# Softmax row sums moved from ScalarE's accumulator into a 65th column of the attention value products

## The chip, the cores and the metric

The kernel runs on one Trainium2 chip, on 8 cores, each with its own 256 tokens. The metric is the device time of the slowest core in microseconds (us); less is better. TensorE (PE, with its weight loads PEld), VectorE (DVE), ScalarE (ACT), GpSimd (POOL) and SyncE (SP) each run their own instruction stream in order. They wait for one another through semaphores.

## The reference

Four layers with residuals and layer norms, all float32: a gated delta-rule attention, a small feed-forward net, a second attention, and a mixture of 8 experts with the top 2 taken. The change is in the second attention:

```python
scores = einsum('bhtd,bhsd->bhts', q, k) * scale + bias        # 16 heads of 64, causal
w = softmax(scores, axis=-1)
out = einsum('bhts,bhsd->bhtd', w, v)                          # then @ Wp + bp
x = x + layernorm(out)
```

## The kernel before

A core's 256 tokens are two groups g of 128 (one per partition). In group 0 a row sees 128 keys, in group 1 it sees 256, so a product over keys is one block for g = 0 and two blocks (b = 0, 1) for g = 1. The order of work on each engine is written out by hand.

The 16 heads go in 8 pairs j, and a pair passes through these steps:

- `score_two` (PE, L680): scores of pairs j and j+1 into a PSUM bank each.
- `finish` (DVE, L1524): adds the bias, writes to `probs` (the profile calls the tile yk_yq), and takes the row minimum of the negated scores. Four `probs` buffers take turns.
- `exps` (ACT, L1163): two exponentials in place, one per head, each with `accum_out=sums[g][...]`, the sum of the row. Each is followed in the profile by an instruction that reads the accumulator.
- `turn` (PE, L691): transposes of the exponentials into a bank `P{g}{j}`.
- `keep` (ACT, L1172): copies that bank to `PT` (profile: T_tiles).
- `values(g, h)` (PE, L704): for h = 0, 1, eight heads by 64 columns of `AV` (profile: D) into one bank `pv{g}{h}`. float32 matmuls are two instructions each, so this is 16 instructions in group 0 and 32 in group 1.
- `normalise(g, h)` (DVE, L1535 and L1539): the reciprocal of 8 sums, then one 128x512 multiply from the bank to `AO` (profile: M_tiles).
- `attn_turn` (PE, L340) transposes `AO` by halves, ACT copies it (L958), `attn_out` (PE, L717 and L722) projects it, and the residual with its norms follows on DVE and ACT.

Around these stand the projections `queries_keys` (PE, L656), `attn_values` (PE, L663, copied to `AV` by DVE and ACT), and between the last pairs of group 1 already the norm, `moe_norm` and `moe_logits` of group 0's experts.

PSUM has 8 banks. `Banks.take` hands them out in rotation, in the order of PE's program, and PE waits before a write until the last user of that bank is done. `AV` lies in a region of D that the first attention holds as `T64` until its last chunk (`u3`) is computed. On POOL the second attention has one instruction, the mask of `bias` (L946), the last of POOL's stream:

```python
keep_state(2)
pool.wait_ge(in_bias, 16)
nc.gpsimd.affine_select(bias[:, :, PART:TOKENS], ...).then_inc(bias_masked, 1)
```

At the time of `u3` the first attention's end runs on DVE and ACT: `roots` (ACT, L1099 and L1101) and `scale_heads` (DVE, L1430: Z times rms, both inputs in SBUF, one for each of four chunks).

Of the kernel before, what the change touches and what calls it, by code (L numbers as in the profile page):

```python
# [127 lines left out]
def heads_of(ap, d=DK):  # L128
    return ap.rearrange("p (n d) -> p n d", d=d)


def sandwich(nc, ins, out):
    with ExitStack() as ctx:
        def sb(name, shape):
            return ctx.enter_context(nc.sbuf_tensor(name, shape, F32))

        def sem(name):
            return ctx.enter_context(nc.semaphore(name))
# [49 lines left out]

        chunk_tiles, D_tile, BK_tile = (sb(n, [PART, 6144]) for n in ("chunk_tiles", "D", "BK"))
        T_tiles, M_tiles = sb("T_tiles", [PART, 4 * HEADS * PART]), sb("M_tiles", [PART, 2 * HEADS * PART])  # L190
# [27 lines left out]
        hidden = [part_of(T_tiles, (2 + g) * HEADS * PART, TILES, PART) for g in range(2)]  # L218
        qT, kT, AV = ([part_of(D_tile, (2 * n + g) * 8 * PART, 8, PART) for g in range(2)] for n in range(3))
        probs = [part_of(yk_yq, i * 2 * TOKENS, 2, TOKENS) for i in range(AHEAD)]  # L220
# [3 lines left out]
        least = [sb(f"least{i}", [PART, 2]) for i in range(AHEAD)]  # L224
        sums, recip = ([sb(f"{n}{g}", [PART, AHEADS]) for g in range(2)] for n in ("sums", "recip"))
        PT = part_of(T_tiles, 0, AHEADS, TOKENS)
# [31 lines left out]
        ffn_prep, w2_scaled, bias_row, f_normed = sem("ffn_prep"), sem("w2_scaled"), sem("bias_row"), sem("f_normed")  # L258
        bias_masked = sem("bias_masked")
        a_normed, scored, exped, recips = sem("a_normed"), sem("scored"), sem("exped"), sem("recips")  # L260
# [6 lines left out]
        def head(n):  # L267
            return slice(n * DK, (n + 1) * DK)
# [54 lines left out]
        with nc.Block() as block:  # L323
            @block.tensor
            def _(pe):
# [368 lines left out]

                def values(g, h):
                    ps = begin(f"pv{g}{h}")
                    for b in range(g + 1):
                        pe.wait_ge(*banks.used_at(f"av{b}{h}"))
                    for n in range(8):
                        m = 8 * h + n  # L700
                        if n % 4 < 2:
                            pe.wait_ge(*banks.used_at(f"P{g}{2 * (m // 4) + m % 2}"))
                        for b in range(g + 1):
                            last = nc.tensor.matmul(ps[:, head(n)], PT[:, m, b * PART:(b + 1) * PART],  # L704
                                                    AV[b][:].rearrange("p j n -> p (j n)")[:, head(m)],
                                                    start=(b == 0), stop=(b == g))
                    last.then_inc(banks.filled(f"pv{g}{h}"), 1)

                def attn_turn(g):
                    for i in range(2):  # L710
                        pe.wait_ge(*banks.used_at(f"pv{g}{i}"))
                        transposed(f"oT{g}{i}", AO[g][:, half(i)], 4)
# [62 lines left out]
                score_two(0, 6)  # L775
                queries_keys(1, 0)
                turn(0, 4)
                turn(0, 5)
                values(0, 0)
                queries_keys(1, 1)  # L780
                turn(0, 6)
                turn(0, 7)
                values(0, 1)
                attn_values(1)

                score_two(1, 0)
# [66 lines left out]
            def _(pool):  # L853
# [96 lines left out]
            def _(act):  # L950
# [205 lines left out]
                def attn_values(g):  # L1156
                    evacuate(f"av{g}1", four(AV[g][:, 4:8, :]))

                def exps(g, j):
                    act.wait_ge(scored, PAIRS * g + j + 1)  # L1160
                    for e in range(2):
                        piece = probs[j % AHEAD][:, e, 0:(g + 1) * PART]
                        last = nc.scalar.activation(piece, piece, ACT.Exp, scale=-1.0, bias=least[j % AHEAD][:, e:e + 1],  # L1163
                                                    accum_out=sums[g][:, pair(j).start + 2 * e:pair(j).start + 2 * e + 1])
                    last.then_inc(exped, 1)

                def keep(g, j):
                    if g == 1 and j == 0:
                        act.wait_ge(*banks.filled_at("pv01"))
# [92 lines left out]
            def _(dve):  # L1262
# [247 lines left out]
                def attn_values(g):  # L1510
                    keep(f"av{g}0", AV[g][:, 0:4, :])

# [18 lines left out]

                def normalise(g, h):
                    dve.wait_ge(exped, PAIRS * g + 4 * h + 4)
                    heads = slice(8 * h, 8 * h + 8)
                    nc.vector.reciprocal(recip[g][:, heads], sums[g][:, heads]).then_inc(recips, 1)  # L1535
                    name = f"pv{g}{h}"
                    dve.wait_ge(recips, 2 * g + h + 1)
                    dve.wait_ge(*banks.filled_at(name))
                    nc.vector.tensor_tensor(heads_of(AO[g][:, half(h)]), heads_of(banks.tile(name)[:]),  # L1539
                                            recip[g][:, heads].unsqueeze(2).to_broadcast([PART, 8, AD]), ALU.mult  # L1540
                                            ).then_inc(banks.used(name), 1)
# [91 lines left out]
                keys(1, 0)  # L1633
                normalise(0, 0)
                keys(1, 1)
                normalise(0, 1)
                attn_values(1)

                for j in range(AHEAD):
# [95 lines left out]
```

## Time and profile before

| | |
|---|---|
| Median of 3 runs | 171.07 us (170.45 to 171.35) |
| The profiled execution's own time | 170.9 us |
| Its span on the slowest core (core 4) | 169.0 us |
| Spans of the 8 cores | 166.6 to 169.0 us |
| PE, DVE, ACT, POOL busy | 76%, 59%, 52%, 26% of the span |

The profile is of core 4. Its span runs from the first to the last instruction. A timeline row gives start, duration, engine, line, operation, output and inputs with shapes, and the idle time before it with what ended that. A chain row gives start, duration and what held the chain that ended last.

### The profile page before, as it was taken

Reading aid. Unit: us, or ns where it says so; the run is one execution under the profiler, and the core shown is the slowest. Engines: PE = TensorE matmul, PEld = TensorE weight load, DVE = VectorE, ACT = ScalarE, POOL = GpSimd, SP = SyncE. Lnnn points to the kernel's source line nnn. Section 1 sums busy time; section 2 is a strip of 40 time slices with the busy share of each in tenths; the row PEclk is TensorE's granted clock in tenths of the full one; section 3 lists DMA queues with packets and bytes.
Section 4 is the critical chain, followed back from the end, with each engine's and each line's share of the span. In section 5 each row is a group of like instructions: output and inputs, shape, how many; then the busy total and the mean of one; then the engine's idle time right before and its main releaser. Section 6 shows DMA issues by size and latency. Waiting matters only on the chain.

```text
span 169.0 us, 4313 instructions; the slowest of 8 cores (166.6 to 169.0 us)
## 1 busy us (share of the span) xinstructions
PE 129.2 (76%) x1714; PEld 97.3 (58%) x1714; DVE 99.5 (59%) x296; ACT 88.3 (52%) x267; POOL 43.6 (26%) x40
## 2 busy tenths in 40 slices
PE   0590693998699599999628968988998969996920
PEld 0470551532165599897617967957977858973300
DVE  3368698999999522447961151376355354616883
ACT  3345459996125764225652549189616968422201
POOL 7100549999940994600000000000000000000000
PEclk9999569999789879999995699999999999999585
DMA  4998999703700000000000000000000000000000
GB/s 91 218 289 298 296 299 304 250 6 121 255 0 0 8 4 4 0 4 4 0 0 4 0 0 2 4 2 0 4 0 0 0 4 2 0 0 0 4 16 16
DMA packets 5415, 10.59 MB, mean 63 GB/s; under 512 B 1098, under 2 KB 3732, under 8 KB 5268
## 3 DMA queue, kind: packets, MB, share of 16 engines
q1 hardware_dynamic: 5396, 10.32, 20.3%
q8 instruction: 14, 0.23, 0.6%
q14 instruction: 5, 0.04, 0.1%
HBM read 10.19 MB, written 0.13 MB: 61 GB/s over the span
## 4 chain that ended last, share of the span: by engine, by line
PE 46%; DVE 32%; ACT 12%; issue 6%; DMA 2%; DVEq 0%; ACTq 0%
PE psum L515 8%; PE psum L704 6%; DVE psum L1357 5%; DVE D L1353 5%; PE psum L427 4%; PE psum L656 4%; ACT yk_yq L1163 3%; DVE yk_yq L1289 3%; PE psum L639 2%; PE psum L722 2%; PE psum L534 2%; PE psum L627 2%; DVE mixed L1586 2%; DMA x_res<-in_x 2%; DVE yk_yq L1524 2%
## 5 line engine op out<-in xcount | busy, mean ns | idle before, releaser
L427 PE MATMUL psum<-M_tiles,xnT_pad 128*64 128x512 f32 x64 | 16.4, 640 | 5.3 <-POOL M_tiles L891 2.9
L1163 ACT ACTIVATE yk_yq<-yk_yq,least 128x128 f32<-128x128 f32 (+1 forms) x32 | 14.2, 445 | 4.6 <-DVEq L1530 4.5
L1524 DVE CUSTOM_DVE_ANT_0 yk_yq<-psum,BK 128x128 f32<-128x128 f32 (+1 forms) x32 | 10.2, 355 | 5.0 <-PE psum L680 2.7
L427 PEld LDWEIGHTS psum<-M_tiles,xnT_pad 128*64 128x64 f32 x64 | 4.3, 139 | 13.0 <-issue 9.5
L1357 DVE TENSOR_TENSOR psum<-psum,D 128x31 f32<-128x31 f32 (+15 forms) x31 | 10.8, 349 | 1.1
L704 PE MATMUL psum<-D,T_tiles 128*128 128x64 f32 x96 | 11.2, 274 | 0.0
L1353 DVE TENSOR_TENSOR D<-D,psum 128x31 f32<-128x31 f32 (+15 forms) x31 | 10.5, 338 | 1.1
L704 PEld LDWEIGHTS psum<-D,T_tiles 128*128 128x128 f32 x96 | 11.0, 192 | 0.0
L515 PE MATMUL psum<-V,D 64*64 64x64 f32 x256 | 9.6, 227 | 0.0
L958 ACT ACTIVATE M_tiles<-psum 128x512 f32<-128x512 f32 x7 | 4.0, 592 | 10.5 <-PE psum L534 6.8
L891 POOL TENSOR_TENSOR M_tiles<-M_tiles,wqkv 128x1024 f32<-128x1024 f32 x4 | 9.3, 2365 | 0.3 <-POOLq L885 0.3
L656 PE MATMUL psum<-xnT_pad,wqkv 128*128 128x128 f32 x64 | 8.2, 280 | 1.2 <-ACT xnT_pad L958 1.2
L515 PEld LDWEIGHTS psum<-V,D 64*64 64x64 f32 x256 | 8.7, 141 | 0.2
L691 PE MATMUL psum<-ident,yk_yq 128*128 128x128 f32 x48 | 7.0, 276 | 2.0 <-ACT yk_yq L1163 2.0
L656 PEld LDWEIGHTS psum<-xnT_pad,wqkv 128*128 128x128 f32 x64 | 7.5, 192 | 1.7 <-ACT xnT_pad L958 1.5
L392 PE MATMUL psum<-yk_yq 64*32 64x64 f32 x128 | 3.9, 311 | 5.7 <-ACT yk_yq L997 5.7
L680 PE MATMUL psum<-D 64*128 64x128 f32 x96 | 7.0, 285 | 1.1 <-DVE D L1505 1.1
L1172 ACT ACTIVATE T_tiles<-psum 128x256 f32<-128x256 f32 (+1 forms) x16 | 7.2, 477 | 0.5 <-PE psum L691 0.5
L680 PEld LDWEIGHTS psum<-D 64*128 64x128 f32 x96 | 5.8, 187 | 2.7 <-DVE D L1505 1.3
L1505 DVE COPY D<-psum 128x512 f32<-128x512 f32 x6 | 4.1, 690 | 5.6 <-PE psum L656 5.3
L691 PEld LDWEIGHTS psum<-ident,yk_yq 128*128 128x128 f32 x48 | 5.4, 143 | 3.3 <-issue 3.2
L1143 ACT ACTIVATE T_tiles<-psum,ffn_shift,ffn_cols 128x128 f32<-128x128 f32 x16 | 6.0, 463 | 2.4 <-PE psum L627 2.4
(225 smaller groups left out, 307.3 us busy)
## 6 DMA issues: line engine op xcount, KB each, us to landing
M_tiles<-in_v_taps SPq DMA_DIRECT2D x1, 2048.0 KB, 11.8
BK<-in_distance_rows SPq DMA_DIRECT2D x1, 2048.0 KB, 21.3
wqkv<-in_wv SPq DMA_DIRECT2D x1, 512.0 KB, 6.0
wz<-in_wz SPq DMA_DIRECT2D x1, 512.0 KB, 13.8
win_rep<-in_win_rep SPq DMA_DIRECT2D x1, 512.0 KB
w_out<-in_wout_rep SPq DMA_DIRECT2D x1, 512.0 KB
wout<-in_wout SPq DMA_DIRECT2D x1, 512.0 KB, 14.5
BK<-in_wp SPq DMA_DIRECT2D x1, 512.0 KB, 15.5
```

The source lines that it names most:

```text
L427: last = nc.tensor.matmul(banks.tile(f"v{C}")[side(s), :], xnT_pad[:, C * SP + tap:(C + 1) * SP + tap], by_half(wv_taps[:, tap, :], s), st ...
L515: last = nc.tensor.matmul(ps(s)[:, own(n, r)], weights(s, n, r), right[side(s), own(n, r)], start=first and (n, r) == OWN_ORDER[0], stop=l ...
L656: last = nc.tensor.matmul(ps[:, j * PART:(j + 1) * PART], w[:, c:c + PART], axT[g][:], start=True, stop=True)
L680: last = nc.tensor.matmul(banks.tile(f"s{g}{i}")[:, c:c + PART], qT[g][at, tile, :], kT[b][at, tile, :], start=True, stop=True)
L691: last = nc.tensor.transpose(ps[:, e * TOKENS + b * PART:e * TOKENS + (b + 1) * PART], probs[j % AHEAD][:, e, c], ident[:])
L704: last = nc.tensor.matmul(ps[:, head(n)], PT[:, m, b * PART:(b + 1) * PART], AV[b][:].rearrange("p j n -> p (j n)")[:, head(m)], start=(b ...
L891: nc.gpsimd.tensor_tensor(wv_taps[:, tap, :], wv_taps[:, tap, :], wqkv[:, 2 * KEYS:], ALU.mult).then_inc(v_scaled, 1)
L1163: last = nc.scalar.activation(piece, piece, ACT.Exp, scale=-1.0, bias=least[j % AHEAD][:, e:e + 1], accum_out=sums[g][:, pair(j).start + 2 ...
L1172: nc.scalar.activation(PT[:, pair(j), cols], banks.tile(f"P{g}{j}")[:] .rearrange("p (e n) -> p e n", e=2)[:, :, cols], ACT.Copy).then_inc ...
L1353: nc.vector.tensor_tensor(part, B_ch[:, r, r + 1:CH].unsqueeze(1).to_broadcast(size), T_ch[:, 0:r + 1, r].unsqueeze(2).to_broadcast(size), ...
L1357: nc.vector.tensor_tensor(below, below, part, ALU.subtract).then_inc(T_steps, 1)
L1524: last = nc.vector.tensor_tensor_reduce(probs[j % AHEAD][:, e, 0:cols], banks.tile(name)[:, e * TOKENS:e * TOKENS + cols], bias[:, pair(j) ...
```

## The change

The value tile `AV` gets a 65th column of ones for each head, so that a value product gives the sum of the row's exponentials beside its 64 outputs. The exponentials lose `accum_out`. Four heads (260 columns) go to a bank instead of eight (512), so `values` and `normalise` run four times per group with half the work each, at places in PE's and DVE's order that are partly earlier. The reciprocal now reads the sums from PSUM. POOL writes the ones ahead of the mask of `bias`, after a wait for `u3` to be copied, since `AV` now reaches to column 6176 of D. `AV` is copied out of PSUM into rows of 65.

```diff
-        qT, kT, AV = (... range(3))
+        qT, kT = (... range(2))
+        AV = [part_of(D_tile, 4096 + g * AHEADS * (AD + 1), AHEADS, AD + 1) for g in range(2)]
...
-                def values(g, h):
-                    ps = begin(f"pv{g}{h}")
+                def values(g, k):
+                    ps = begin(f"pv{g}{k}")
+                    pe.wait_ge(ones_made, 2)
                     for b in range(g + 1):
-                        pe.wait_ge(*banks.used_at(f"av{b}{h}"))
-                    for n in range(8):
-                        m = 8 * h + n
-                        if n % 4 < 2:
-                            pe.wait_ge(*banks.used_at(f"P{g}{2 * (m // 4) + m % 2}"))
+                        pe.wait_ge(*banks.used_at(f"av{b}{k // 2}"))
+                    for j in (2 * k, 2 * k + 1):
+                        pe.wait_ge(*banks.used_at(f"P{g}{j}"))
+                    for n in range(4):
+                        m = 4 * k + n
                         for b in range(g + 1):
-                            last = nc.tensor.matmul(ps[:, head(n)], PT[:, m, b * PART:(b + 1) * PART], ...
+                            last = nc.tensor.matmul(ps[:, n * (AD + 1):(n + 1) * (AD + 1)], PT[:, m, b * PART:(b + 1) * PART],
+                                                    AV[b][:, m, :], start=(b == 0), stop=(b == g))
...  # PE order, group 1
                 score_two(1, 6)
+                values(1, 0)
                 turn(1, 4)
                 turn(1, 5)
                 moe_norm(0)
-                values(1, 0)
+                values(1, 1)
                 moe_logits(0)
                 turn(1, 6)
                 turn(1, 7)
-                values(1, 1)
+                values(1, 2)
+                values(1, 3)
...  # POOL
                 keep_state(2)
+                pool.wait_ge(*banks.used_at("u3"))
+                for g in range(2):
+                    nc.gpsimd.memset(AV[g][:, :, AD:AD + 1], 1.0).then_inc(ones_made, 1)
                 pool.wait_ge(in_bias, 16)
...  # ACT
-                        last = nc.scalar.activation(piece, piece, ACT.Exp, scale=-1.0, bias=least[j % AHEAD][:, e:e + 1],
-                                                    accum_out=sums[g][:, ...])
+                        last = nc.scalar.activation(piece, piece, ACT.Exp, scale=-1.0, bias=least[j % AHEAD][:, e:e + 1])
...  # DVE
-                def normalise(g, h):
-                    dve.wait_ge(exped, PAIRS * g + 4 * h + 4)
-                    heads = slice(8 * h, 8 * h + 8)
-                    nc.vector.reciprocal(recip[g][:, heads], sums[g][:, heads]).then_inc(recips, 1)
+                def normalise(g, k):
+                    dve.wait_ge(*banks.filled_at(name))
+                    heads = slice(4 * k, 4 * k + 4)
+                    products = heads_of(banks.tile(name)[:, 0:4 * (AD + 1)], AD + 1)
+                    nc.vector.reciprocal(recip[g][:, heads], products[:, :, AD]).then_inc(recips, 1)
+                    dve.wait_ge(recips, 4 * g + k + 1)
+                    nc.vector.tensor_tensor(heads_of(AO[g][...]), products[:, :, 0:AD],
+                                            recip[g][:, heads].unsqueeze(2).to_broadcast([PART, 4, AD]), ALU.mult)
...  # DVE order, group 1
                 finish(1, 6)
+                normalise(1, 0)
                 finish(1, 7)
+                normalise(1, 1)
                 moe_top(0)
-                normalise(1, 0)
+                normalise(1, 2)
+                normalise(1, 3)
                 moe_probs(0)
                 moe_ranks(0)
-                normalise(1, 1)
```

In group 0, PE has `values(0, 0)` after `queries_keys(1, 0)`, `values(0, 1)` after `turn(0, 5)`, `values(0, 2)` after `turn(0, 7)` and `values(0, 3)` after `attn_values(1)`. DVE has `normalise(0, 0)` and `(0, 1)` ahead of `keys(1, 1)`, then `(0, 2)`, `attn_values(1)` and `(0, 3)`, and after them `finish(1, 0)`.

## Rows read from the trace of the kernel before

**Rows 1.** The page: busy time, and the granted TensorE clock in 40 slices.

```profile
PE 129.2 (76%) x1714; PEld 97.3 (58%) x1714; DVE 99.5 (59%) x296; ACT 88.3 (52%) x267; POOL 43.6 (26%) x40
...
PEclk9999569999789879999995699999999999999585
```

**Rows 2.** The view of the cores, the slowest one.

```profile
core 4: 169.0 us, clock 0.914
```

**Rows 3.** The chain that ended last, second attention (start, us, what).

```profile
110.58 1.65 ACT yk_yq L1163 x8
...
115.77 0.88 ACT yk_yq L1163 x4
...
116.86 2.05 PE psum L656 x16
...
128.86 2.14 ACT yk_yq L1163 x8
...
139.97 0.33 PE psum L340
140.30 3.64 PE psum L704 x32
...
145.28 3.53 PE psum L704 x32
...
148.90 0.70 DVE M_tiles L1539
```

**Rows 4.** Timeline of ACT, 137.9 to 142 us.

```profile
137.94 0.51 ACT L1163 ACTIVATE yk_yq<-yk_yq,least 128x256 f32<-128x256 f32 x1 [1.09 <-DVEq L1530]
138.36 0.19 ACT L1163 ACTIVATION_READ_ACCUMULATOR yk_yq<-yk_yq,least 128x1 f32 x1
138.45 0.49 ACT L1163 ACTIVATE yk_yq<-yk_yq,least 128x256 f32<-128x256 f32 x1
...
141.69 0.57 ACT L1172 ACTIVATE T_tiles<-psum 128x512 f32<-128x512 f32 x1
```

**Rows 5.** Groups by line and shape, 100 to 152 us (busy us, mean ns, idle before).

```profile
L1163 ACT ACTIVATION_READ_ACCUMULATOR yk_yq<-yk_yq,least 128x1 f32 x32 | 6.0, 189 | 0.0
...
L1524 DVE CUSTOM_DVE_ANT_0 yk_yq<-psum,BK 128x256 f32<-128x256 f32 x16 | 6.2, 423 | 3.5 <-PE psum L680 2.3 <-DVE least L1524 1.0 <-DVE x_res L1441 0.3
```

**Rows 6.** Timeline of DVE, `normalise(1, 0)` and the first and last of `moe_ranks(0)`.

```profile
144.73 0.19 DVE L1535 RECIPROCAL recip<-sums 128x8 f32<-128x8 f32 x1
144.96 0.69 DVE L1539 TENSOR_TENSOR M_tiles<-psum,recip 128x512 f32<-128x512 f32 x1
145.56 0.21 DVE L1565 TENSOR_TENSOR above<-prob 128x64 f32<-128x64 f32 x1
...
146.92 0.23 DVE L1573 TENSOR_SCALAR gates<-chosen,row_sum 128x8 f32<-128x8 f32 x1
```

**Rows 7.** Timelines of POOL, DVE and ACT, 54 to 80 us.

```profile
54.94 1.28 DVE L1372 SCALAR_TENSOR_TENSOR T_tiles<-chunk_tiles,of_chunk,T_tiles 128x1024 f32<-128x1024 f32 x1
...
55.05 2.29 POOL L937 TENSOR_TENSOR D<-T_tiles,chunk_tiles 128x512 f32<-128x512 f32 x1 [6.78 <-DVE chunk_tiles L1369]
...
58.52 1.25 POOL L937 TENSOR_TENSOR D<-T_tiles,chunk_tiles 128x512 f32<-128x512 f32 x1
...
70.00 2.00 POOL L946 TENSOR_SCALAR_AFFINE_SELECT BK<-BK 128x2048 f32<-128x2048 f32 x1
...
77.98 0.60 ACT L958 ACTIVATE V<-psum 128x512 f32<-128x512 f32 x1 [0.81 <-PE psum L515]
...
79.04 1.29 DVE L1430 TENSOR_TENSOR Z<-Z,rms 128x512 f32<-128x512 f32 x2 [0.87 <-ACT rms L1101]
```

**Rows 8.** The chain that ended last, 66 to 92 us, `scale_heads(2)` and `(3)`.

```profile
84.72 1.28 DVE Z L1430 x2
```

**Rows 9.** Timeline of PE: matmuls after the clock fell, and the gap in group 1.

```profile
91.67 2.13 PE L627 MATMUL psum<-xnT_pad,win_rep 128*128 128x128 f32 x9
...
139.18 0.63 PE L691 MATMUL psum<-ident,yk_yq 128*128 128x128 f32 x4 [1.38 <-ACT yk_yq L1163]
```

More of the change, by code:

```diff
@@ L187, in sandwich @@
             sb(n, [PART, LANES]) for n in ("head64", "tail64", "tail_first", "span_decay", "head_out"))
-        chunk_tiles, D_tile, BK_tile = (sb(n, [PART, 6144]) for n in ("chunk_tiles", "D", "BK"))
+        chunk_tiles, D_tile, BK_tile = (sb(n, [PART, size]) for n, size in (("chunk_tiles", 6144), ("D", 6176), ("BK", 6144)))
         T_tiles, M_tiles = sb("T_tiles", [PART, 4 * HEADS * PART]), sb("M_tiles", [PART, 2 * HEADS * PART])
@@ L218, in sandwich @@
         hidden = [part_of(T_tiles, (2 + g) * HEADS * PART, TILES, PART) for g in range(2)]
-        qT, kT, AV = ([part_of(D_tile, (2 * n + g) * 8 * PART, 8, PART) for g in range(2)] for n in range(3))
+        qT, kT = ([part_of(D_tile, (2 * n + g) * 8 * PART, 8, PART) for g in range(2)] for n in range(2))
+        AV = [part_of(D_tile, 4096 + g * AHEADS * (AD + 1), AHEADS, AD + 1) for g in range(2)]
         probs = [part_of(yk_yq, i * 2 * TOKENS, 2, TOKENS) for i in range(AHEAD)]
@@ L224, in sandwich @@
         least = [sb(f"least{i}", [PART, 2]) for i in range(AHEAD)]
-        sums, recip = ([sb(f"{n}{g}", [PART, AHEADS]) for g in range(2)] for n in ("sums", "recip"))
+        recip = [sb(f"recip{g}", [PART, AHEADS]) for g in range(2)]
         PT = part_of(T_tiles, 0, AHEADS, TOKENS)
@@ L693, in turn @@
                     last.then_inc(banks.filled(f"P{g}{j}"), 1)
-                def values(g, h):
-                    ps = begin(f"pv{g}{h}")
+                def values(g, k):
+                    ps = begin(f"pv{g}{k}")
+                    pe.wait_ge(ones_made, 2)
                     for b in range(g + 1):
-                        pe.wait_ge(*banks.used_at(f"av{b}{h}"))
-                    for n in range(8):
-                        m = 8 * h + n
-                        if n % 4 < 2:
-                            pe.wait_ge(*banks.used_at(f"P{g}{2 * (m // 4) + m % 2}"))
+                        pe.wait_ge(*banks.used_at(f"av{b}{k // 2}"))
[3 more added lines that the diff above has]
+                        m = 4 * k + n
                         for b in range(g + 1):
[L704 to L707, printed above, removed]
+                            last = nc.tensor.matmul(ps[:, n * (AD + 1):(n + 1) * (AD + 1)], PT[:, m, b * PART:(b + 1) * PART],
+                                                    AV[b][:, m, :], start=(b == 0), stop=(b == g))
+                    last.then_inc(banks.filled(f"pv{g}{k}"), 1)
                 def attn_turn(g):
                     for i in range(2):
-                        pe.wait_ge(*banks.used_at(f"pv{g}{i}"))
+                        pe.wait_ge(*banks.used_at(f"pv{g}{2 * i}"))
+                        pe.wait_ge(*banks.used_at(f"pv{g}{2 * i + 1}"))
                         transposed(f"oT{g}{i}", AO[g][:, half(i)], 4)
@@ L776, in _ @@
                 queries_keys(1, 0)
+                values(0, 0)
                 turn(0, 4)
                 turn(0, 5)
-                values(0, 0)
+                values(0, 1)
                 queries_keys(1, 1)
@@ L782, in _ @@
                 turn(0, 7)
-                values(0, 1)
+                values(0, 2)
                 attn_values(1)
+                values(0, 3)
                 score_two(1, 0)
@@ L1156, in attn_values @@
                 def attn_values(g):
-                    evacuate(f"av{g}1", four(AV[g][:, 4:8, :]))
+                    act.wait_ge(*banks.filled_at(f"av{g}1"))
+                    nc.scalar.activation(AV[g][:, 8:16, 0:AD], heads_of(banks.tile(f"av{g}1")), ACT.Copy).then_inc(banks.used(f"av{g}1"), 1)
                 def exps(g, j):
@@ L1162, in exps @@
                         piece = probs[j % AHEAD][:, e, 0:(g + 1) * PART]
-                        last = nc.scalar.activation(piece, piece, ACT.Exp, scale=-1.0, bias=least[j % AHEAD][:, e:e + 1],
-                                                    accum_out=sums[g][:, pair(j).start + 2 * e:pair(j).start + 2 * e + 1])
+                        last = nc.scalar.activation(piece, piece, ACT.Exp, scale=-1.0, bias=least[j % AHEAD][:, e:e + 1])
                     last.then_inc(exped, 1)
@@ L1168, in keep @@
                     if g == 1 and j == 0:
-                        act.wait_ge(*banks.filled_at("pv01"))
+                        act.wait_ge(*banks.filled_at("pv03"))
                     act.wait_ge(*banks.filled_at(f"P{g}{j}"))
@@ L1510, in attn_values @@
                 def attn_values(g):
-                    keep(f"av{g}0", AV[g][:, 0:4, :])
+                    dve.wait_ge(*banks.filled_at(f"av{g}0"))
+                    nc.vector.tensor_copy(AV[g][:, 0:8, 0:AD], heads_of(banks.tile(f"av{g}0"))).then_inc(banks.used(f"av{g}0"), 1)
                 def finish(g, j):
@@ L1530, in finish @@
                     dve.sem_inc(scored)
-                def normalise(g, h):
-                    dve.wait_ge(exped, PAIRS * g + 4 * h + 4)
-                    heads = slice(8 * h, 8 * h + 8)
-                    nc.vector.reciprocal(recip[g][:, heads], sums[g][:, heads]).then_inc(recips, 1)
-                    name = f"pv{g}{h}"
-                    dve.wait_ge(recips, 2 * g + h + 1)
-                    dve.wait_ge(*banks.filled_at(name))
-                    nc.vector.tensor_tensor(heads_of(AO[g][:, half(h)]), heads_of(banks.tile(name)[:]),
-                                            recip[g][:, heads].unsqueeze(2).to_broadcast([PART, 8, AD]), ALU.mult
+                def normalise(g, k):
+                    name = f"pv{g}{k}"
+                    dve.wait_ge(*banks.filled_at(name))
+                    heads = slice(4 * k, 4 * k + 4)
+                    products = heads_of(banks.tile(name)[:, 0:4 * (AD + 1)], AD + 1)
+                    nc.vector.reciprocal(recip[g][:, heads], products[:, :, AD]).then_inc(recips, 1)
+                    dve.wait_ge(recips, 4 * g + k + 1)
+                    nc.vector.tensor_tensor(heads_of(AO[g][:, 4 * k * AD:(4 * k + 4) * AD]), products[:, :, 0:AD],
+                                            recip[g][:, heads].unsqueeze(2).to_broadcast([PART, 4, AD]), ALU.mult
                                             ).then_inc(banks.used(name), 1)
@@ L1634, in _ @@
                 normalise(0, 0)
+                normalise(0, 1)
                 keys(1, 1)
-                normalise(0, 1)
+                normalise(0, 2)
                 attn_values(1)
+                normalise(0, 3)
                 for j in range(AHEAD):
```

2 lines of the change are left out of this document (1 added, 1 removed).

## The prediction, made before the changed kernel was seen

> **What bounds the kernel now.** I read the page first. PE is the busiest engine at 76% and no engine is full [rows 1], so the busy shares do not name a bound and the change must be priced where the chain of waits passes. The view of the cores gives core 4 as the slowest [rows 2]; all numbers are its own. Its profiled execution took 170.9 us for a span of 169.0 us, so 1.9 us lie around the span, and it is 0.17 us under the median of 171.07 us.
>
> The chain through the second attention changes hands [rows 3]. From 110.58 to 116.86 us it is ACT and DVE: three pairs of exponentials lie on it. From 116.86 us it is PE without a gap until group 1's scores. At 128.86 us it is ACT again, later the norm of group 0 and a pair at 137.94 us [rows 4]. From 139.97 us it is PE: the transpose for the experts, `values(1, 0)` 3.64 us, then logits and turns, `values(1, 1)` 3.53 us from 145.28 us, and the last multiply at 148.90 us [rows 3]. A second place matters, because the change adds a wait to POOL's stream: around 79 us the chain is DVE's `scale_heads` (L1430), which starts as soon as ACT's roots are done [rows 7].
>
> **The accumulator reads.** 32 reads go, 6.0 us busy at 189 ns [rows 5]. They overlap their neighbours: the exponential starts at 137.94, its read at 138.36, the next exponential at 138.45 us [rows 4]. An ACTIVATE runs 0.49 to 0.51 us, and on this engine the next starts about 0.1 us before its predecessor's end, so without the read the next starts where the read did. A read costs 0.09 us in line, a pair of heads 0.18 us, all 32 together 2.9 us of ACT. Only the pairs on the chain count:
> - 110.58 us, two pairs [rows 3]: the second waits for DVE's `finish(0, 1)`, so the first pair's gain is half lost: 0.27 us.
> - 115.77 us, one pair: 0.18 us.
> - 128.86 us, two pairs and more, paced by DVE's `finish`: 0.18 us once.
> - 137.94 us, one pair: 0.18 us.
>
> That makes 0.81 us at the start of `exps(1, 6)`, with nothing else moved.
>
> **The value products.** Their number stays. One takes 3.53 / 32 = 0.110 us [rows 3], while 16 matmuls of 128 columns (`queries_keys`) take 2.05 us, 0.128 us each. Twice the columns cost 0.018 us more, 0.0003 us a column, so the 65th is free. Upper bound for the odd row length of 65: the 128-column price, 0.018 x 64 on the chain = 1.2 us; lower bound 0. I take 0, as a 64-column product sits on a floor that is not its columns. The wider copies into `AV` keep their element count: 0.
>
> **The new place of `values(1, 0)`.** Half of it now stands ahead of `turn(1, 4)`, where PE waits 1.38 us [rows 9]. It needs pairs 0 and 1 kept, which is done. The second quarter is after `moe_norm(0)` and waits at its start for pair 3's `keep`, which before it needed only in its second half. That `keep` starts at 141.69 us [rows 4] behind `exps(1, 6)`. So a wait takes the place of the old one: 141.69 - 0.81 - 0.18 (`exps(1, 6)` itself) = 140.70, copied by 141.27, PE from 141.3 us after 1.5 us idle. Then 16 products 1.8, logits and turns as before (140.30 + 3.64 = 143.94 to 145.28, 1.35), and 32 products 3.55: 148.0 instead of 148.81 us. Gain so far 0.8 us.
>
> **The last normalise.** Before: 0.70 us for 128x512 [rows 3], its reciprocal long done. After: reciprocal to multiply 0.23 us [rows 6], then 128x256 from PSUM, for which `finish` with the same shape shows 0.42 us [rows 5]: 0.65 us. Gain 0.05 us.
>
> **What the new order queues behind a wait.** DVE's `finish(1, 0)` now stands behind `normalise(0, 3)`, whose bank is filled 1.1 us ahead of the first score of group 1; it takes 0.65 us: free. `moe_top(0)` stands behind `normalise(1, 1)`, which ends about 0.6 us after the second quarter, as the logits arrive: at most 0.3 us, and hidden by the 1.8 us of `values(1, 2)`. `moe_ranks(0)`, 145.56 to 147.15, 1.6 us [rows 6], stands behind the last normalise, and is covered by the transposes and projection on PE, some 3.1 us. The bank rotation shifts: I followed it name by name, and each bank's last user is done before its new taker except `pv10`, which wants pair 1's `keep`, needed anyway. Free.
>
> **POOL.** Before, the mask of `bias` ran 70.00 to 72.00 us [rows 7]. It is not needed until the first `finish`, just ahead of 110.58 us, so 9 us more cost it nothing. But POOL now waits for `u3`, copied at 77.98 + 0.60 = 78.58 us. With 0.1 us to wake and two small memsets the mask starts at about 78.8 and would end at 80.8 us. It reads SBUF, and at 79.04 us DVE starts L1430 with two inputs in SBUF, on the chain. What two such instructions do to each other is seen once [rows 7]: POOL's L937 starts 0.11 us after DVE's L1372, which has two SBUF inputs, and takes 2.29 us where the same instruction alone takes 1.25 us; DVE keeps its 1.28 us. The later one stood until 0.13 us before the other's end. Here POOL is the earlier. No row shows that order. Bounds: 0, if DVE is never held, and by the mirror of L937 80.8 - 0.13 - 79.04 = 1.63 us. I take 1.63, as the only row with such a meeting is one of full waiting. Should DVE win by chance, the mask slips between the two L1430 or in front of L1422 and holds that for about as long; so the order hardly saves it. From there the chain runs through DVE's in-order work and what waits for it up to the last `scale_heads` at 84.72 us [rows 8] and the norm behind it, so the whole delay reaches the end.
>
> The Trainium skill (SBUF — State Buffer, "Who interferes with whom") says that a VectorE instruction with two SBUF inputs contends with a GpSimd instruction that reads SBUF, and that issue order decides which one blocks. L937 agrees for one order; for the other the page would give the full stop that I took from the mirror.
>
> **Sum.** -0.81 and the rest of the last stage, together -0.8; normalise -0.05; POOL +1.63: +0.8 us. Span 169.0 + 0.8 = 169.8, time of such an execution 171.7, against the median 171.07 + 0.8 = **171.85 us**.
>
> **Rivals.**
> - *DVE is not held by POOL* (0.33). For it: DVE kept its time when it met POOL. Against: it was the earlier one then. Time 171.07 - 0.85 = 170.2 us, 169.8 to 170.6; this is the other side, and it decides from a stop under 0.85 us.
> - *The hold is there and the attention's gain is not* (0.12): the stop for pair 3's `keep` is 0.8 us longer, or the 65-column rows cost up to 1.2 us. Time 171.07 + 1.63 + 0 to 1.2 = 172.7 to 173.9 us.
> - *The clock falls* (0.05). The 1.5 us hole before the second quarter follows a busy PE; before, a hole of 1.38 us [rows 9] in the same stretch left the clock at full [rows 1]. When it did fall, after the idle stretch near 87 us, matmuls of 128 columns took 2.13 / 9 = 0.24 us for 0.128 [rows 9]. Some 16 to 32 matmuls so: 2 to 4 us on top, 173.5 to 176 us.
> - *Forecast, the hold and the gain* (0.50): 171.4 to 172.4 us.
>
> **How the numbers follow.** A change under 0.5% (0.86 us, so 170.2 to 171.9) is what a measurement of this kernel can hardly tell from none. Two cases lie on its edges. The forecast has its middle at 171.85: 0.24 of its 0.50 above the edge, 0.26 within. The first rival has its middle at 170.2: with what else an idler ScalarE may give, 0.24 of its 0.33 below the edge, 0.09 within. The two slow rivals hold 0.17, all slower in themselves, but 0.03 of it would come without POOL's hold and then fall below the edge or within it. Faster 0.26, within 0.5% 0.36, slower 0.38. The range reaches down into the first rival and up into the second: 169.9 to 173.1 us; the forecast's own range is 171.4 to 172.4.
>
> **What would show it.** Right: no accumulator reads in the profile; the second exponential 0.40 to 0.42 us after the first; L704's successor at 0.110 us a product; the mask at 78.8 us, and DVE's first `scale_heads` starting or ending 1.6 us late while POOL's mask keeps 2.0 us; PE idle about 1.5 us before the second quarter of group 1's products. The stretch from `u3`'s copy to the last `attn_turn` would be 0.8 us longer, its second half 0.85 us shorter. Wrong: `scale_heads` still 0.46 us behind `u3`'s copy with 0.69 us each (then 170.2 us), or a product over 0.12 us.

## The result: 4.9% slower, and the profile after

The changed kernel takes 179.32 us (median of 5 executions, 179.18 to 179.33) against 171.07 us: ratio 1.0486, 95% interval 1.0442 to 1.0530. The forecast was 171.85 us, with a range of 169.9 to 173.1 us. The profiled execution took 179.18 us. The ratios in this document leave out executions in which a few cores, or one die, ran at a lower clock than the rest and so set the time alone. These are the page's busy times and granted clock, then the view of its slowest core, which answer to [rows 1] and [rows 2].

```profile
PE 137.7 (78%) x1714; PEld 106.6 (60%) x1714; DVE 102.8 (58%) x304; ACT 86.5 (49%) x235; POOL 43.8 (25%) x42
...
PEclk9998599998799579999675999999999995556965
```

```profile
core 0: 177.1 us, clock 0.854
```

ACT has 32 instructions less, as it should. PE has the same 1714 instructions and 8.5 us more busy time. The clock row says why: four low slices stand near its end, where [rows 1] had 9s.

First the stage that went as forecast. The chain in time order, around the roots and the first `scale_heads`, then the timelines of POOL and DVE there (they answer to [rows 7]):

```profile
78.86 0.60 ACT V L970
79.46 0.20 ACT rms L1111
79.68 0.22 ACT rms L1113
79.92 0.49 DVE Z L1442
80.41 1.68 issue
82.09 0.68 DVE Z L1442
```

```profile
79.52 0.17 POOL L956 MEMSET D<- 128x16 f32 x2 [8.60 <-ACT V L970]
79.62 2.00 POOL L958 TENSOR_SCALAR_AFFINE_SELECT BK<-BK 128x2048 f32<-128x2048 f32 x1
```

```profile
79.92 2.85 DVE L1442 TENSOR_TENSOR Z<-Z,rms 128x512 f32<-128x512 f32 x2 [0.87 <-ACT rms L1113]
```

POOL's mask starts 0.16 us after `u3` is copied (79.46 us) and keeps its 2.00 us. DVE's two multiplies, started 0.30 us later, need 2.85 us where they needed 1.29: a stop of 1.56 us (the chain has 1.68 us of "issue" there). The forecast had 1.63 us. All 8 cores have the same 2.85 us.

Now the second attention. The first fence is the chain from the exponentials of pair 6 on, the second PE's timeline over the same time, the third ACT's, the fourth the windows (length, busy times with counts of PE, PEld, DVE, ACT and POOL, then the granted clock):

```profile
142.25 0.91 ACT yk_yq L1176 x2
143.16 0.49 ACT T_tiles L1184
143.65 0.14 issue
143.79 1.97 PE psum L709 x16
145.76 0.20 PE psum L738 x2
145.96 1.80 PE psum L693 x8
147.76 6.72 PE psum L709 x32
154.48 1.87 PE psum L342 x8
156.35 0.72 PE psum L722 x2
157.07 3.73 PE psum L727 x16
```

```profile
141.59 0.27 PE L342 MATMUL psum<-ident,xn 128*128 128x128 f32 x1
143.79 1.97 PE L709 MATMUL psum<-D,T_tiles 128*128 128x65 f32 x16 [1.92 <-ACT T_tiles L1184]
```

```profile
142.25 0.91 ACT L1176 ACTIVATE yk_yq<-yk_yq,least 128x256 f32<-128x256 f32 x2 [0.75 <-DVEq L1543]
143.07 0.57 ACT L1184 ACTIVATE T_tiles<-psum 128x512 f32<-128x512 f32 x1
```

```profile
140.00:144.00 4.00, 2.08 (x19) 1.90 (x19) 2.65 (x14) 3.13 (x9) 0.00 (x0) 1.00 0.01 2
144.00:146.00 2.00, 2.00 (x19) 2.00 (x19) 0.18 (x1) 1.76 (x5) 0.00 (x0) 0.94 0.00 0
146.00:162.00 16.00, 16.00 (x68) 14.40 (x68) 3.72 (x16) 3.02 (x7) 0.00 (x0) 0.50 0.00 1
162.00:166.00 4.00, 3.74 (x12) 1.58 (x11) 3.44 (x13) 1.04 (x4) 0.00 (x0) 0.90 0.00 0
```

The wait that the prediction named is there. The second quarter stands behind pair 3's `keep`, which stands behind `exps(1, 6)` on ACT, which itself waits 0.75 us for DVE; PE is idle for 1.92 us. From `u3`'s copy to the end of this hole it is 143.79 - 79.46 = 64.33 us. The forecast gives 141.3 + 1.63 - 78.58 = 64.35 us. Up to here the sum holds on this core, and part of that is luck. The core that the forecast was built on spent some 7 us at the half clock between 88 and 96 us; core 0 of the changed kernel spends some 10 us there between 84 and 98 us. Core 4, with some 7 us like the old one, has 63.48 us for this stretch, 0.9 us under the forecast; the seven others, with some 10 us, have 64.1 to 64.3.

Then it fails. The first 16 products still take 1.97 us. About 2 us after the hole's end the granted clock falls from 1.00 to 0.50, that is from 2.4 to 1.2 GHz, and it stays there for 16 us although PE is busy in 16.00 of 16.00 us. 32 products take 6.72 us where 32 took 3.53 us at full clock [rows 3]. All 8 cores of the profiled execution have this hole (1.92 or 1.93 us) and this fall, which starts 1.0 to 2.0 us after the hole's end and lasts about 17 us.

### The profile page after: what moved, and what is told of

It reads as the page before. It is cut to its first block, busy times and chain, and to the rows that moved or that the text cites. A ratio compares the mean times of both kernels' runs of the same rounds, so it can differ in the third digit from the quotient of the medians.

```text
span 177.1 us, 4301 instructions; the slowest of 8 cores (174.5 to 177.1 us)
## 1 busy us (share of the span) xinstructions
PE 137.7 (78%) x1714; PEld 106.6 (60%) x1714; DVE 102.8 (58%) x304; ACT 86.5 (49%) x235; POOL 43.8 (25%) x42
## 4 chain that ended last, share of the span: by engine, by line
PE 47%; DVE 32%; ACT 10%; issue 7%; POOL 1%; DVEq 0%; POOLq 0%; ACTq 0%
PE psum L517 8%; PE psum L709 7%; DVE psum L1369 5%; DVE D L1365 5%; PE psum L429 4%; PE psum L658 3%; PE psum L727 3%; DVE yk_yq L1537 3%; DVE yk_yq L1301 3%; PE psum L641 2%; PE psum L629 2%; PE psum L536 2%; ACT yk_yq L1176 2%; DVE mixed L1599 2%; PE psum L693 2%
## 5 line engine op out<-in xcount | busy, mean ns | idle before, releaser
L429 PE MATMUL psum<-M_tiles,xnT_pad 128*64 128x512 f32 x64 | 16.9, 657 | 5.5 <-POOL M_tiles L900 3.2
L709 PE MATMUL psum<-D,T_tiles 128*128 128x65 f32 x96 | 14.9, 320 | 1.9 <-ACT T_tiles L1184 1.9
L709 PEld LDWEIGHTS psum<-D,T_tiles 128*128 128x128 f32 x96 | 14.6, 239 | 2.7 <-issue 2.6
L1176 ACT ACTIVATE yk_yq<-yk_yq,least 128x128 f32<-128x128 f32 (+1 forms) x32 | 12.8, 447 | 6.1 <-DVEq L1543 5.7
L517 PE MATMUL psum<-V,D 64*64 64x64 f32 x256 | 10.7, 243 | 0.0
L517 PEld LDWEIGHTS psum<-V,D 64*64 64x64 f32 x256 | 9.8, 156 | 0.2
L1550 DVE RECIPROCAL recip<-psum 128x4 f32<-128x4 f32 x8 | 1.5, 183 | 11.8 <-PE psum L709 11.5
L693 PE MATMUL psum<-ident,yk_yq 128*128 128x128 f32 x48 | 7.7, 300 | 0.4 <-ACT yk_yq L1176 0.4
L394 PEld LDWEIGHTS psum<-yk_yq 64*32 64x32 f32 x128 | 3.4, 169 | 6.4 <-issue 6.4
L608 PE MATMUL psum<-wout,HT 128*128 128x128 f32 x32 | 6.5, 390 | 0.8 <-ACT HT L1117 0.8
```

Source lines behind the costliest of these rows:

```text
L394: last = nc.tensor.matmul(slot((5, 6), n, C, quad(2 * s + b)), keys, right, start=True, stop=True)
L429: last = nc.tensor.matmul(banks.tile(f"v{C}")[side(s), :], xnT_pad[:, C * SP + tap:(C + 1) * SP + tap], by_half(wv_taps[:, tap, :], s), st ...
L517: last = nc.tensor.matmul(ps(s)[:, own(n, r)], weights(s, n, r), right[side(s), own(n, r)], start=first and (n, r) == OWN_ORDER[0], stop=l ...
L693: last = nc.tensor.transpose(ps[:, e * TOKENS + b * PART:e * TOKENS + (b + 1) * PART], probs[j % AHEAD][:, e, c], ident[:])
L709: last = nc.tensor.matmul(ps[:, n * (AD + 1):(n + 1) * (AD + 1)], PT[:, m, b * PART:(b + 1) * PART], AV[b][:, m, :], start=(b == 0), stop= ...
```

## Experiments

In what follows, a fallen core is one whose span is over 172.8 us; in e1, whose cores lie between 172.9 and 175.9 us, the line is less clear than elsewhere. The span tells that a core was slow, not where its clock fell: that is known only for the one execution of each kernel that has a trace. The changed kernel has 32 fallen of 40 (cores times executions), the kernel before 7 of 352, in 4 of 44 executions. Four of these 7 are one whole die in one execution. The traced execution of the kernel before has none.

The runs e1 to e4, e5 to e8 and e9 to e11 were made on three chips; the kernel before took 170.88, 170.91 and 171.32 us on them. "By the ratios" means that each kernel was taken against the kernel before on its own chip.

**Fill the hole (e2_fill_hole).** To the changed kernel, products into the hole:

```diff
                     ps = begin(f"pv{g}{k}")
+                    if (g, k) == (1, 1):
+                        for _ in range(8):
+                            nc.tensor.matmul(ps[:, 0:AD + 1], PT[:, 0, 0:PART], AV[0][:, 0, :], start=True, stop=True)
```

> The changed kernel with 16 matmul instructions more, ahead of the wait for pair 3 in the second quarter of group 1: 8 products of 65 columns into the bank that the real ones then overwrite. They add work and take no wait away. Theory A: PE's hole shrinks from 1.92 to about 0.2 us, the granted clock stays full from 140 to 155 us, and the 5 to 6 us that the value products, the transposes and the projection lost come back: 173 to 174.5 us. Rival B (the clock falls in that stretch for another reason, as the amount of work or the shape of the products): no gain, 179 us or more.

Measured: 173.0 us, ratio to before 1.0121 [1.0087, 1.0155], 4 of 32 fallen. The four executions took 172.59, 172.69, 173.31 and 181.85 us; the fallen cores are the four of one die in the last, which has no trace (their mean clock is 0.78 to 0.80, against 0.85 to 0.89 in the changed kernel's fallen cores). PE's timeline and windows on its slowest core:

```profile
141.65 1.90 PE L703 MATMUL psum<-D,T_tiles 128*128 128x65 f32 x16
143.74 1.97 PE L712 MATMUL psum<-D,T_tiles 128*128 128x65 f32 x16 [0.19 <-ACT T_tiles L1187]
...
146.65 3.69 PE L712 MATMUL psum<-D,T_tiles 128*128 128x65 f32 x32
```

```profile
142.00:146.00 4.00, 3.81 (x35) 3.70 (x35) 1.62 (x10) 3.44 (x8) 0.00 (x0) 1.00 0.01 2
146.00:154.00 8.00, 7.66 (x67) 7.16 (x66) 3.21 (x14) 2.38 (x5) 0.00 (x0) 1.00 0.01 2
```

The real products start at the same time, 143.74 us, and the clock stays at full through the products and the projection, on all 8 cores of this execution. 16 instructions that compute nothing useful make the kernel 6.3 us faster (3.65% by the ratios). So the hole's idle time was not what cost; the clock behind it was. What is left over the kernel before, 1.2% or 2.1 us, is near what the hold (the stop of DVE by POOL's mask) costs in e5 and e9 below, less what the rest of the change gains in e6.

**A hole in the kernel before (e3_hole_in_before).** `values(1, 0)` waits at its start for all four of its pairs:

```diff
                     ps = begin(f"pv{g}{h}")
+                    if (g, h) == (1, 0):
+                        for j in range(4):
+                            pe.wait_ge(*banks.used_at(f"P{g}{j}"))
```

> The kernel before with one wait more: its first eight-head value product of group 1 waits at its start for all four pairs to be kept, not for two of them half way. Nothing of the change is in it. Theory A: PE waits about 2.1 us from 140.3 to 142.4 us, the clock falls behind it, and the kernel takes 1.9 us for the wait plus some 4 to 5 us for the clock: 176 to 178 us. Rival B: only the wait, 173 us.

Measured: 183.13 us, ratio 1.0722 [1.0686, 1.0757], 32 of 32 cores fallen. PE's timeline on its slowest core:

```profile
138.99 0.63 PE L691 MATMUL psum<-ident,yk_yq 128*128 128x128 f32 x4 [1.39 <-ACT yk_yq L1166]
...
142.32 7.06 PE L707 MATMUL psum<-D,T_tiles 128*128 128x64 f32 x32 [2.22 <-ACT T_tiles L1175]
...
151.31 6.93 PE L707 MATMUL psum<-D,T_tiles 128*128 128x64 f32 x32
```

Without a 65th column, a memset or a moved mask, the added hole of 2.22 us brings the fall. It does not stand alone: the old hole of 1.39 us is still there just ahead of it, which the changed kernel fills with its first quarter. So this run shows that holes of PE are enough for the fall, not that one hole of some length is. The direction of the result was expected, its size not: 12.2 us for 2.22 us of waiting. Here all 64 instructions of the products ran at the half clock.

**The mask first (e1_mask_first).** To the changed kernel, POOL's mask back ahead of the wait for `u3`:

```diff
                 keep_state(2)
+                pool.wait_ge(in_bias, 16)
+                nc.gpsimd.affine_select(bias[:, :, PART:TOKENS], ...).then_inc(bias_masked, 1)
                 pool.wait_ge(*banks.used_at("u3"))
                 for g in range(2):
                     nc.gpsimd.memset(AV[g][:, :, AD:AD + 1], 1.0).then_inc(ones_made, 1)
-                pool.wait_ge(in_bias, 16)
-                nc.gpsimd.affine_select(bias[:, :, PART:TOKENS], ...).then_inc(bias_masked, 1)
```

> The changed kernel with POOL's mask of the bias ahead of the wait for u3 and of the two memsets, where it stood before; all else as changed. Theory A (two separate costs: POOL's mask holds DVE's scale_heads for 1.56 us, and a hole of 1.92 us on PE before the second quarter of group 1's value products lets the clock fall): scale_heads back to 1.29 us for two, so 1.6 us off or more if the low clock near 90 us gets shorter too, 176.5 to 177.7 us against 179.3; the clock still falls behind the hole. Rival B (the long low clock at 146 to 163 us comes from the upset at 80 us): the second fall goes too, under 173 us.

Measured: 177.41 us, ratio 1.0380 [1.0351, 1.0410], 32 of 32 fallen. DVE's multiplies are back to their time:

```profile
79.08 1.29 DVE L1442 TENSOR_TENSOR Z<-Z,rms 128x512 f32<-128x512 f32 x2 [0.88 <-ACT rms L1113]
```

That is 1.9 us off (1.8 by the ratios), for a stop of 1.56 us. The hole of 1.92 us and the fall behind it are there on all 8 traced cores: the fall does not need the hold.

**The mask late, in the kernel before (e5_mask_late_in_before).**

```diff
                 keep_state(2)
+                pool.wait_ge(*banks.used_at("u3"))
                 pool.wait_ge(in_bias, 16)
```

> The kernel before with one wait more on POOL: its mask of the bias waits for u3 to be copied, as in the changed kernel, but writes no ones. Nothing else of the change. Theory A: the mask meets scale_heads, DVE's two L1430 take 2.8 us for 1.29, and the longer idle of PE adds to the low clock near 85 to 95 us: 1.6 to 2.5 us on top of 170.9. Rival (the memsets into DVE's tile, not the mask, do it): no change.

Measured: 173.02 us, ratio 1.0132 [1.0086, 1.0178], no core of 32 fallen. POOL's and DVE's timelines:

```profile
79.57 2.00 POOL L947 TENSOR_SCALAR_AFFINE_SELECT BK<-BK 128x2048 f32<-128x2048 f32 x1 [8.68 <-ACT V L959]
```

```profile
79.88 2.83 DVE L1431 TENSOR_TENSOR Z<-Z,rms 128x512 f32<-128x512 f32 x2 [0.88 <-ACT rms L1102]
```

One moved wait holds DVE for 1.54 us and costs 2.2 us of the whole.

**The reads alone (e4_no_reads_alone).** The kernel before without `accum_out`; `sums` is set once to a constant, so the softmax row sums are left out of the computation.

```diff
-  ... bias=least[j % AHEAD][:, e:e + 1], accum_out=sums[g][...])
+  ... bias=least[j % AHEAD][:, e:e + 1])
```

> The kernel before without accum_out on the exponentials and nothing else of the change: the 32 accumulator reads are gone, and the sums are set to 128 once at the start, so the row sums are left out of the computation. My sum for the reads was 0.8 us at the start of the last pairs, less what PE then hides. Theory: 170.2 to 170.7 us against 171.1. Rival: an idler chain opens a longer hole on PE or moves the clock, and it is no faster: 171 us or more.

Measured: ratio 0.9969 [0.9929, 1.0009], but 6 of 80 fallen, one in each of 6 of 10 executions, so that the plain median is 177.73 us. In ACT's timeline two exponentials take 0.91 us, as in the changed kernel:

```profile
138.09 0.91 ACT L1165 ACTIVATE yk_yq<-yk_yq,least 128x256 f32<-128x256 f32 x2 [1.09 <-DVEq L1531]
```

The interval, -1.2 to +0.2 us, holds the 0.81 us of the forecast, and does not prove it. The hole ahead of `turn(1, 5)` is 1.19 to 1.20 us here. So in 6 of its 10 executions the kernel without the reads took 177 us or more, against 4 of 44 in the kernel before, although its ratio is below 1. Where these six cores fell is not traced.

**Mask first, and the order of `values(1, 0)` undone (e6_mask_and_order).** PE again runs the turns of pairs 4 and 5 and `moe_norm(0)` first, then both quarters; DVE's `normalise(1, 0)` moves behind `finish(1, 7)`.

```diff
                 score_two(1, 6)
-                values(1, 0)
                 turn(1, 4)
                 turn(1, 5)
                 moe_norm(0)
+                values(1, 0)
                 values(1, 1)
```

> The changed kernel with the mask first and with the first quarter of group 1's value products back behind the experts' norm, where the eight-head product stood, and DVE's second finish ahead of the first normalise again. The 65th column, the quarters and the missing reads stay. Theory A: no hole over 1.6 us on PE in that stretch, clock full, so the bare gain of the reads and the shorter normalise: 170.0 to 170.6 us against 170.9. Rival (the quarters themselves cost): 171.5 us or more.

Measured: ratio 0.9947 [0.9918, 0.9975], but 13 of 104 fallen, in 9 of 13 executions, so that the plain median is 178.58 us. The hole is 1.20 or 1.21 us on the 8 cores of the traced execution, and none of them fell.

**That order alone, mask late (e7_order_only).** To the changed kernel, the order edits of e6 without its edit on POOL; on DVE these are:

```diff
                 finish(1, 6)
-                normalise(1, 0)
                 finish(1, 7)
+                normalise(1, 0)
```

> The changed kernel with only the order of the value products undone, as in the kernel with mask and order; POOL's mask still late. Theory A: the clock stays full from 140 to 155 us and the hold with its low clock near 85 us stays: 1.6 to 2.5 us over the kernel with both undone, 172 to 173 us. Rival (the fall at 145 us needs only the upset at 80 us): 177 us or more.

Measured: 181.84 us, 39 of 48 fallen. No ratio is given, as five of the six executions have cores of both kinds. The expected 172 to 173 us were missed by far: undoing the order did not keep the clock up while the mask was late. The same hole on two cores of one execution, first core 0, then core 3:

```profile
139.77 0.63 PE L693 MATMUL psum<-ident,yk_yq 128*128 128x128 f32 x4 [1.21 <-ACT yk_yq L1176]
140.56 0.33 PE L342 MATMUL psum<-ident,xn 128*128 128x128 f32 x1 [0.16 <-DVE xn L125]
140.88 6.51 PE L709 MATMUL psum<-D,T_tiles 128*128 128x65 f32 x32
```

```profile
137.50 0.63 PE L693 MATMUL psum<-ident,yk_yq 128*128 128x128 f32 x4 [1.21 <-ACT yk_yq L1176]
138.29 0.33 PE L342 MATMUL psum<-ident,xn 128*128 128x128 f32 x1 [0.16 <-DVE xn L125]
138.60 3.91 PE L709 MATMUL psum<-D,T_tiles 128*128 128x65 f32 x32
```

One falls, the other doesn't. So the length of the hole alone does not decide. The two cores differ well ahead of it. Their windows from 82 to 86 us, core 0 first:

```profile
82.00:86.00 4.00, 3.22 (x18) 3.02 (x17) 3.79 (x7) 3.01 (x7) 0.00 (x0) 0.68 0.00 0
```

```profile
82.00:86.00 4.00, 2.41 (x20) 2.07 (x19) 3.72 (x8) 1.93 (x6) 0.00 (x0) 1.00 0.00 0
```

Both had the same stop of DVE, but core 0 had a stretch at the half clock here, beside the one near 90 us that both have. This sorts all 8 cores of the execution: 0, 1, 2, 4 and 7 have the earlier stretch and fell, 3, 5 and 6 do not and did not fall. It is no rule for other kernels. In e5 seven cores of eight have it, with a hole of 1.38 us, and none fell; in e1 no core has it, and all fell behind 1.92 us.

**That hole filled (e10_order_and_fill).** To e7, five products of the identity ahead of `turn(1, 5)`'s wait:

```diff
                     ps = begin(f"P{g}{j}")
+                    if (g, j) == (1, 5):
+                        for _ in range(5):
+                            nc.tensor.matmul(ps[:, 0:AD + 1], ident[:], ident[:, 0:AD + 1], start=True, stop=True)
```

> The kernel with TensorE's order undone and a late mask, in which 39 of 48 cores fell behind a hole of 1.21 us, with five products of 128 by 65 of the identity (10 instructions, about 1.1 to 1.2 us by those of e2_fill_hole) put into that hole, after TensorE has its bank for turn(1,5). They leave the output as it is. If the hole is what lets the clock fall, no more than 1 core in 20 falls and the time is 171 to 172.5 us. If the fall comes from what went before (the longer stretch at a low clock near 85 to 98 us), it stays as common and the median is 181 to 182.

Measured: 173.13 us, ratio 1.0128 [1.0091, 1.0165], 0 of 32 fallen; the time is 0.6 us above the expected 171 to 172.5. Everything ahead of the hole is as in e7, the late mask too, and all 8 traced cores have the earlier low stretch. The hole is necessary for the fall here as well, and the rival (the low clock of 85 to 98 us as its cause) is out as a sufficient one.

**Half the filling (e11_half_fill).** To e2:

```diff
-                        for _ in range(8):
+                        for _ in range(4):
```

> The changed kernel with half of the filling: 4 products (8 instructions, about 0.95 us) in the hole of 1.92 us, which leaves about 0.97 us idle with the mask late. If a hole must be longer than some 1.2 us for the clock to fall, no core falls and the time is 173 us as with all 8. If what counts is the idle time over a stretch together with what came before, some cores fall; if nearly all fall, the time is 179 to 180 us.

Measured: 179.85 us, ratio 1.0500 [1.0432, 1.0568], 27 of 32 fallen. PE's timeline on core 4:

```profile
142.02 1.00 PE L703 MATMUL psum<-D,T_tiles 128*128 128x65 f32 x8
144.11 2.13 PE L712 MATMUL psum<-D,T_tiles 128*128 128x65 f32 x16 [1.08 <-ACT T_tiles L1187]
```

All 8 traced cores fell behind this hole. Core 1, which by its span of 171.1 us counts as not fallen, was back at full clock after 3.4 us:

```profile
146.00:150.00 4.00, 4.00 (x29) 4.00 (x27) 0.61 (x2) 0.98 (x2) 0.00 (x0) 0.73 0.00 0
```

The others stayed at half for about 17 us. So 1.08 us of idle time in this place was enough, while 1.38 us a little earlier in the kernel before [rows 9] brought no fall on any of its 8 traced cores. This expectation's first branch (nothing under some 1.2 us) is refuted.

**Take the cause of the hole away (e8_keeps_earlier).** Mask first, and on ACT pair 3's `keep`, with the copy of the experts' norm, no longer behind `exps(1, 6)`:

```diff
                 keep(1, 2)
-                exps(1, 6)
                 keep(1, 3)
+                keep_norm("mT", 0)
+                exps(1, 6)
                 exps(1, 7)
                 keep(1, 4)
-                keep_norm("mT", 0)
```

> The changed kernel with the mask first and, on ScalarE, pair 3's keep and the copy of the experts' transposed norm ahead of the exponentials of pair 6, in the 0.75 us in which ScalarE waited for DVE; PE's order as changed. Theory A: the second quarter follows the transpose without a hole, PE's early quarter now fills the old wait of 1.38 us, the clock stays full: 1 to 1.5 us less than the kernel with mask and order, 168.7 to 169.6 us, faster than both. Rival (the wait moves to the exponentials of pairs 6 and 7): 170 us or more.

Measured: 169.46 us, ratio 0.9914 [0.9891, 0.9937], 0 of 48 fallen: 0.9% under the kernel before. PE's timeline at the place of the old hole:

```profile
139.23 0.27 PE L342 MATMUL psum<-ident,xn 128*128 128x128 f32 x1
139.78 1.97 PE L709 MATMUL psum<-D,T_tiles 128*128 128x65 f32 x16 [0.27 <-ACT T_tiles L1184]
```

**The same with the mask late (e9_keeps_mask_late).** To the changed kernel, the edit on ACT alone. Against e8 that is:

```diff
-                pool.wait_ge(in_bias, 16)
-                nc.gpsimd.affine_select(bias[:, :, PART:TOKENS], ...).then_inc(bias_masked, 1)
                 pool.wait_ge(*banks.used_at("u3"))
                 for g in range(2):
                     nc.gpsimd.memset(AV[g][:, :, AD:AD + 1], 1.0).then_inc(ones_made, 1)
+                pool.wait_ge(in_bias, 16)
+                nc.gpsimd.affine_select(bias[:, :, PART:TOKENS], ...).then_inc(bias_masked, 1)
```

> The kernel with the keeps earlier, with POOL's mask put back behind its wait for u3. No hole of 1.9 us is left ahead of turn(1,5) here, so this prices the hold of DVE by POOL alone: if the two causes add, the time is 169.5 us plus the 1.6 to 2.1 us that the hold cost (1.9 between the changed kernel and mask first, 2.1 in the kernel before), so 171.1 to 171.6, and no core's clock falls behind 141 us. The rival: a late mask makes a fall more likely even without a long hole, as it seemed to do with the order undone (39 of 48 cores against 13 of 104); then several cores fall and the median is over 175.

Measured: 172.41 us, ratio 1.0072 [1.0038, 1.0105], 0 of 80 fallen. The two causes are separate, but the hold is dearer than expected: 1.0072 / 0.9914 is 1.6%, 2.7 us. Part of it is PE's clock. Windows of e8, then of e9, on the slowest core of each:

```profile
82.00:86.00 4.00, 2.44 (x20) 2.04 (x18) 3.68 (x8) 3.06 (x8) 0.00 (x0) 1.00 0.00 0
...
94.00:98.00 4.00, 4.00 (x31) 3.76 (x30) 0.73 (x3) 2.38 (x8) 0.00 (x0) 0.88 0.00 0
```

```profile
82.00:86.00 4.00, 2.19 (x12) 1.80 (x13) 3.93 (x6) 1.82 (x3) 0.43 (x1) 0.82 0.00 0
...
94.00:98.00 4.00, 4.00 (x21) 4.00 (x20) 0.00 (x0) 2.39 (x7) 0.00 (x0) 0.50 0.00 0
```

While DVE is held, PE waits for it (1.17 us at 83 us in e9, no wait there in e8); its clock falls earlier and comes back later. The other cores are alike: between 82 and 98 us each of the 8 cores of e9 spends about 10 us at the half clock, in two stretches, the first from 82 or 84 us; in e8 seven cores spend 3.4 us there and one 6.8, in one stretch behind 86 us.

## Why the prediction was wrong, step by step

- **The accumulator reads** (0.81 us): the reads went, and the second exponential follows as forecast (0.91 us for two). Their worth alone is only bounded, by e4, which also shows fallen cores in more of its executions.
- **The 65th column is free**: right. From the start of 32 products to the start of the next instruction it is 3.52 us in e2 (146.65 to 150.17), as the 3.53 us of 64 columns [rows 3]. The 1.97 us for 16 behind a hole (0.123 us each, over the forecast's sign of 0.12) are no price of the column: the next instruction starts after 1.80 us, as forecast. The chain has 8 of group 0 in 0.84 us, 0.105 us each.
- **The new place of `values(1, 0)`**: this is the step that failed. The wait was named rightly, and its length nearly (1.92 us for 1.5). But it entered the sum as idle time only. That a hole of 1.38 us had "left the clock at full" served as evidence that a longer one would, and the clock rival got 0.05 of the chances and 2 to 4 us. It costs 6.3 us (changed kernel against e2), 6.5 by the ratios of the half filling and the full one, and 8.7 between the medians of e7 and e10 (9.1 with each taken against the kernel before on its own chip). The rival's price was too low as well: it counted 16 to 32 matmuls at the half clock, and the clock stayed there for 16 us and 68 matmuls.
- **The last normalise** (0.05 us): from reciprocal to multiply 0.22 us, then 0.42 us, as forecast; the 0.05 us itself is below what any run can tell.
- **POOL**: the mechanism was right and its local size too (1.56 us for 1.63), and so was the choice of the forecast over the rival that DVE is not held. Its worth for the whole was too small: 1.9 us (e1), 2.2 (e5), 2.7 (e9 against e8) and 3.1 (e10 against e6). The sum let the delay through to the end, and nothing on top; on top comes more time at the half clock between 82 and 98 us.

Together, in us against before: hold +1.9 to +3.1, clock +6.2, and -0.9 for the rest (e6's ratio, mask first, order near the old one) make +7.2 to +8.4, for a measured +8.3. With the hole filled the changed kernel has 173.0 us, just inside the range and over the forecast's own 171.4 to 172.4.

The Trainium skill (SBUF — State Buffer, "Who interferes with whom") has the shared port pair of VectorE and GpSimd as an exclusive lock. The changed kernel shows the order that the kernel before didn't: POOL first, and two SBUF inputs on DVE wait, 2.85 us for 1.29. The same skill (TensorE: Matmul & The Clock Gate, "HAM oscillation — how this bites in real kernels") describes waits for data between groups of matmuls that drop the clock to half, so that the next group starts at it. Here the trace agrees on the drop; the group behind the hole still began at full clock, and the half clock then lasted 16 us of full work.

**What stays open.** A hole of PE is needed for the fall in this stretch (it is gone with the hole in e2, e10 and e8), and holes alone bring it in e3. What decides at a given hole is not settled: 1.21 us gave 13 of 104 fallen cores with the mask first and 39 of 48 with it late, 1.08 us gave 27 of 32 right ahead of the second quarter, and 1.38 us in the kernel before gave 7 of 352, and 0 of 32 with the mask late (e5). Time since an earlier low clock, what PE did just before, and the work of the other cores differ between these, and no run separates them. For e4, e6 and the kernel before the place of the fall is not traced either, nor for the execution of 181.85 us in e2. Why the clock stayed at half under a busy PE is open too.

## What to carry to other kernels

Price an idle gap of TensorE by what runs behind it, not by its length: ahead of this dense group of float32 matmuls holes of 1.1 to 1.9 us cost 6 to 9 us, and one of 1.38 us that did no harm a little earlier proved nothing. Look at every core of every execution: a kernel can have better executions than the old one and still a worse median (e4, e6). Look which copy each moved matmul group waits for, and put that copy ahead of the other work in its engine's queue; dummy matmuls in the hole test the cause. When an instruction is added to GpSimd's stream ahead of an old one, check what VectorE does at the old one's new time.

## What the hardware showed beside

- The granted clock can stay at 0.50 for 16 us while PE is busy in all of them (changed kernel, 146 to 162 us). On another core, behind a hole of 1.08 us, it was back after 3.4 us (e11, core 1).
- It can differ from core to core in one execution, for the same hole of 1.21 us: core 0 fell, core 3 did not (e7).
- The price of the half clock is nearly the full factor for these products: 32 in 6.72 us for 3.53, and 16 of 128 columns in 3.73 us for 2.00.
- A mask of POOL over 128x2048, 0.30 us ahead, stops a DVE multiply with both inputs in SBUF for 1.54 to 1.56 us, and keeps its own 2.00 us.
